# Second layer of a graph block: two pairs of batches as float16 parts, and one Z copy moved

## What was changed

Pairs 4 and 6 (the fifth and seventh) leave `y_full`. GpSimd scales and shifts their first half in place, ScalarE rectifies their second half in place, VectorE rectifies the first and rounds both to float16, and GpSimd subtracts for the low part. TensorE multiplies them by float16 parts of W2 in three products. VectorE's roundings stand between the statistics of a pair and the low part of the output of the pair before. The last copy of Z out of PSUM moves from ahead of the first relu to behind the relus of the first half.

```diff
+            pool.tensor_copy(w2s[:, 0], w2t[:, :, :]).then_inc(w2_hi, 1)
+            pool.wait_ge(w2_hi, 1)
+            pool.tensor_tensor(w2s[:, 1], w2t[:, :, :], w2s[:, 0], ALU.subtract).then_inc(w2_lo, 1)
...
+            def cut_first(k, p):
+                pool.tensor_scalar(cut(p, 0), cut(p, 0), bnw[:, 4, 0:1], bnw[:, 5, 0:1], ALU.mult,
+                                   ALU.add).then_inc(y_scaled, 1)
+            def part_low(k, p, h):
+                pool.wait_ge(y_part_hi, HT * k + h + 1)
+                pool.tensor_tensor(y_split[:, k % 2, h, 1], cut(p, h), y_split[:, k % 2, h, 0],
+                                   ALU.subtract).then_inc(y_part_lo, 1)
...
-                for n, (b, h, k) in enumerate(Z_LAST if last else Z_TURNS):
+                for n, (b, h, k) in enumerate(Z_LAST[:-1] if last else Z_TURNS):
...
                 relu(1, h, 0, 2 * N).then_inc(y_full_ready, 2)
-            for p in range(2, PAIRS):
-                hidden(p)
-                out_high(p - 2)
-            out_high(PAIRS - 2)
+                if h == 0:
+                    act.wait_ge(bank_read, U_OUT)
+                    b_last, h_last, k_last = Z_LAST[-1]
+                    act.activation(z_all[:, h_last, ...], banks[:, k_last, :], ACT.Copy).then_inc(act_read, 1)
...
+            hidden(2)
+            hidden(3)
+            cut_second(4)
+            out_high(0)
+            hidden(5)
+            out_high(1)
+            cut_second(6)
+            out_high(2)
+            hidden(7)
+            for p in range(3, PAIRS - 1):
+                out_high(p)
             out_high(PAIRS - 1)
...
+            def part_high(k, h):
+                p = SPLIT_PAIRS[k]
+                if h == 0:
+                    dve.wait_ge(y_scaled, k + 1)
+                    dve.tensor_scalar(cut(p, 0), cut(p, 0), 0.0, None, ALU.max).then_inc(y_cut0, 1)
+                dve.wait_ge((y_cut0, y_cut1)[h], k + 1)
+                dve.tensor_copy(y_split[:, k % 2, h, 0], cut(p, h)).then_inc(y_part_hi, 1)
+
+            part_high(0, 0)
             for n in range(2):
                 out_stats(n)
             for p in range(1, PAIRS - 1):
                 for n in (2 * p, 2 * p + 1):
                     out_stats(n)
+                if p <= 3:
+                    part_high(p // HT, p % HT)
                 out_low(p - 1)
...
+                if p in SPLIT_PAIRS:
+                    q = SPLIT_PAIRS.index(p)
+                    pe.wait_ge(w2_lo, 1)
+                    for i, (part, h, k) in enumerate(((0, 0, 0), (0, 0, 1), (0, 1, 0), (0, 1, 1), (1, 0, 0), (1, 1, 0))):
+                        if n % 2 == 0 and k == 0:
+                            pe.wait_ge(y_part_lo if part else y_part_hi, q * HT + h + 1)
+                        mm = pe.matmul(banks[:, (HALF + n) % NB, :], w2s[:, k, h, :],
+                                       y_split[:, q % 2, h, part, n % 2 * N:(n % 2 + 1) * N], start=(i == 0),
+                                       stop=(i == 5))
```

More of the change, by code:

```diff
@@ L332, in resnorm_kernel @@
         y_full = s01[:, :, :, :].rearrange("p k t c -> p (k t c)").rearrange("p (q h n) -> p q h n", q=2, h=HT)
+        y_split = m_pow[:, 0:2].rearrange("p q h t m -> p q (h t m)").rearrange("p q (h k n) -> p q h k n", h=HT, k=2)
+        w2s = m_pow[:, 2].rearrange("p h t m -> p (h t m)")[:, 0:2 * HT * D].rearrange("p (k h d) -> p k h d", k=2, h=HT)
         y_fin = feats[:, 0:2].rearrange("p i b h n -> p (i b h n)").bitcast(F32).rearrange(
@@ L405, in resnorm_kernel @@
         y_full_ready = sem("y_full_ready")
+        w2_hi = sem("w2_hi")
+        w2_lo = sem("w2_lo")
+        y_scaled = sem("y_scaled")
+        y_cut0 = sem("y_cut0")
+        y_cut1 = sem("y_cut1")
+        y_part_hi = sem("y_part_hi")
+        y_part_lo = sem("y_part_lo")
         o_hi = sem("o_hi")
@@ L501, in resnorm_kernel, with cut @@
         FIN_DONE = {p: max(n for n, step in enumerate(FIN_STEPS) if step[0] == p) + 1 for p in range(PAIRS)}
+        SPLIT_PAIRS = (4, 6)
+        WHOLE_PAIRS = tuple(p for p in range(PAIRS) if p not in SPLIT_PAIRS)
+        def cut(p, h):
+            return z_all[:, h, p * 2 * N:(p + 1) * 2 * N]
         def out_place(n, b):
@@ L644, in _ @@
                 pool.tensor_tensor(bnw[:, 1, h:h + 1], bnw[:, 0, h:h + 1], half[:, 0:1], ALU.pow).then_inc(bn_rstd, 1)
+            def cut_first(k, p):
[5 more added lines that the diff above has]
+                                   ALU.subtract).then_inc(y_part_lo, 1)
+            pool.wait_ge(affine_ready, 1)
+            for k, p in enumerate(SPLIT_PAIRS):
+                g, left = p * 2 // GB, ACT_PER - (GB * HT - 2)
+                pool.wait_ge(act_read, ACT_SETUP + g * ACT_PER + left if g == G - 1 else ACT_SETUP + (g + 1) * ACT_PER)
+                cut_first(k, p)
+            for k, p in enumerate(SPLIT_PAIRS):
+                for h in range(HT):
+                    part_low(k, p, h)
             pool.wait_ge(bn_var, HT + 1)
@@ L836, in relu @@
             def relu(p, h, a, e):
-                return act.activation(y_full[:, p % 2, h, a:e], z_all[:, h, p * 2 * N + a:p * 2 * N + e], ACT.Relu,
+                return act.activation(y_full[:, WHOLE_PAIRS.index(p) % 2, h, a:e], z_all[:, h, p * 2 * N + a:p * 2 * N + e], ACT.Relu,
                                       scale=bnw[:, 4, h:h + 1], bias=bnw[:, 5, h:h + 1])
             def hidden(p):
-                if p >= 2:
-                    act.wait_ge(matmuls_done, U_OUT + 2 * (p - 2) + 2)
+                i = WHOLE_PAIRS.index(p)
+                if i >= 2:
+                    act.wait_ge(matmuls_done, U_OUT + 2 * WHOLE_PAIRS[i - 2] + 2)
                 for h in range(HT):
@@ L850, in out_high @@
                 act.activation(o_split[:, p, 0, :], out_banks(p), ACT.Copy, scale=X_SCALE / Z_SCALE).then_inc(o_hi, 1)
-            act.wait_ge(act_read, ACT_SETUP + G * ACT_PER)
+            act.wait_ge(act_read, ACT_SETUP + G * ACT_PER - 1)
             act.wait_ge(affine_ready, 1)
@@ L859, in _, with cut_second @@
                 relu(1, h, 0, 2 * N).then_inc(y_full_ready, 2)
-            for p in range(2, PAIRS):
-                hidden(p)
-                out_high(p - 2)
-            out_high(PAIRS - 2)
+                if h == 0:
+                    act.wait_ge(bank_read, U_OUT)
+                    b_last, h_last, k_last = Z_LAST[-1]
+                    act.activation(z_all[:, h_last, ((G - 1) * GB + b_last) * N:((G - 1) * GB + b_last + 1) * N],
+                                   banks[:, k_last, :], ACT.Copy).then_inc(act_read, 1)
+            act.wait_ge(act_read, ACT_SETUP + G * ACT_PER)
+            def cut_second(p):
+                act.activation(cut(p, 1), cut(p, 1), ACT.Relu, scale=bnw[:, 4, 1:2],
+                               bias=bnw[:, 5, 1:2]).then_inc(y_cut1, 1)
+            hidden(2)
[9 more added lines that the diff above has]
+                out_high(p)
             out_high(PAIRS - 1)
@@ L1372, in _ @@
             dve.memset(shift_rows, 0.0)
+            def part_high(k, h):
+                p = SPLIT_PAIRS[k]
+                if k >= 2:
+                    dve.wait_ge(matmuls_done, U_OUT + 2 * SPLIT_PAIRS[k - 2] + 2)
+                if h == 0:
[4 more added lines that the diff above has]
+            part_high(0, 0)
             for n in range(2):
@@ L1840, in _ @@
             keep_warm(9)
-            pe.wait_ge(act_read, ACT_SETUP + G * ACT_PER)
             for h in range(HT):
@@ L1851, in _ @@
                         mm.then_inc(matmuls_done, 1)
+            pe.wait_ge(act_read, ACT_SETUP + G * ACT_PER)
             for n in range(4, B):
@@ L1857, in _ @@
                     pe.wait_ge(o_saved, p - PLACES + 1)
+                if p in SPLIT_PAIRS:
[7 more added lines that the diff above has]
+                                       stop=(i == 5))
+                    mm.then_inc(matmuls_done, 1)
+                    continue
+                i = WHOLE_PAIRS.index(p)
                 for h in range(HT):
                     if n % 2 == 0:
-                        pe.wait_ge(y_full_ready, p * 2 * HT + 2 * (h + 1))
+                        pe.wait_ge(y_full_ready, i * 2 * HT + 2 * (h + 1))
                     mm = pe.matmul(banks[:, (HALF + n) % NB, :], w2t[:, h, :],
-                                   y_full[:, p % 2, h, n % 2 * N:(n % 2 + 1) * N], start=(h == 0), stop=(h == HT - 1))
+                                   y_full[:, i % 2, h, n % 2 * N:(n % 2 + 1) * N], start=(h == 0), stop=(h == HT - 1))
                 mm.then_inc(matmuls_done, 1)
```

## What the kernel has to compute

```python
agg = einsum('nm,bmd->bnd', A_hat, features)
h   = relu(batchnorm(agg @ W1.T + b1, g1, be1))   # 256 hidden columns
out = batchnorm(h @ W2.T + b2, g2, be2)           # 128 columns
x   = layernorm(x + out)
```

## The kernel as it stood

| what | value |
|---|---|
| time, median of 3 runs (lowest, highest) | 415.06 us (414.94, 415.13) |
| the profiled execution: its own time | 414.49 us |
| the profiled execution: its span | 412.7 us |
| busy share of the span: TensorE, VectorE, ScalarE, GpSimd | 97%, 76%, 51%, 39% |
| the chain of waits: ten float16 matmuls of 512 columns at 381.46 us (L1867) | 2.16 us |
| windows: busy of TensorE, VectorE, ScalarE in 365 to 370 us | 5.00, 3.88, 5.00 us |

### Its profile

The page is one execution under the profiler, slowest core; times in us unless marked ns, Lnnn a source line. Parts: engine busy times, 40 slices in busy tenths (PEclk is TensorE's granted clock), DMA queues, the critical chain, the costliest instruction groups (busy, mean ns, idle before and its releaser), DMA issues.

```text
span 412.7 us, 9416 instructions
## 1 busy us (share of the span) xinstructions
PE 401.1 (97%) x3831; PEld 300.4 (73%) x3831; DVE 314.4 (76%) x810; ACT 212.2 (51%) x421; POOL 161.4 (39%) x163
## 2 busy tenths in 40 slices
PE   8999999999999999999999999999999999899991
PEld 5555549999468999964899998468999964344671
DVE  7986788999596577786777588596668776478994
ACT  6534645533893331269534033882331277897295
POOL 1008845453743622155354123544522262000374
PEclk9999999999999999999999999999999999999997
DMA  6520000003062000302800003080000003900067
GB/s 189 116 41 2 1 0 3 2 2 103 1 177 30 2 2 2 102 3 76 129 2 2 3 2 103 0 203 2 2 3 2 2 2 118 392 0 0 2 200 209
DMA packets 35927, 23.01 MB, mean 56 GB/s; under 512 B 17311, under 2 KB 34350, under 8 KB 34862
## 3 DMA queue, kind: packets, MB, share of 16 engines
q1 hardware_dynamic: 35460, 22.23, 19.5%
q10 hardware_dynamic: 426, 0.20, 0.2%
HBM read 9.84 MB, written 8.39 MB: 44 GB/s over the span
## 4 chain that ended last, share of the span: by engine, by line
PE 94%; DVE 2%; ACT 2%; issue 1%; POOL 0%; ACTq 0%
PE banks L1445 23%; PE banks L1447 23%; PE banks L1446 23%; PE banks L1810 7%; PE banks L1861 5%; PE banks L1815 3%; PE banks L1875 2%; PE banks L1848 2%; ACT feats L871 1%; PE banks L1867 1%; DVE stats L1332 1%; PE banks L1457 1%; PE banks L1493 1%; PE banks L1888 0%; PE banks L1558 0%
## 5 line engine op out<-in xcount | busy, mean ns | idle before, releaser
L1445 PE MATMUL banks<-coef,feats 128*128 128x128 f16 x576 | 97.1, 219 | 0.0
L1446 PE MATMUL banks<-coef,feats 128*128 128x128 f16 x576 | 97.1, 219 | 0.0
L1447 PE MATMUL banks<-coef,feats 128*128 128x128 f16 x576 | 97.1, 219 | 0.0
L592 POOL TENSOR_TENSOR s_x<-s,s_x 128x512 f16<-128x512 f32 x24 | 31.0, 1293 | 73.4 <-ACT s_x L779 50.1
L1445 PEld LDWEIGHTS banks<-coef,feats 128*128 128x128 f16 x576 | 56.4, 98 | 0.2
L1446 PEld LDWEIGHTS banks<-coef,feats 128*128 128x128 f16 x576 | 56.4, 98 | 0.1
L1447 PEld LDWEIGHTS banks<-coef,feats 128*128 128x128 f16 x576 | 56.4, 98 | 0.0
L812 ACT ACTIVATE s<-s,shift,rstd 128x128 f32<-128x128 f32 x64 | 27.8, 482 | 38.4 <-POOL shift L563 38.3
L1156 DVE SCALAR_TENSOR_TENSOR s<-banks,s 128x512 f32<-128x512 f32 x64 | 42.2, 687 | 7.0 <-PE banks L1447 6.1
L610 POOL TENSOR_TENSOR feats<-x_all,feats 128x512 f16<-128x512 f32 x24 | 27.5, 1158 | 31.1 <-ACT feats L765 30.7
L1156 DVE SCALAR_TENSOR_TENSOR x_all<-banks,x_all 128x512 f32<-128x512 f32 x42 | 27.7, 689 | 13.8 <-PE banks L1447 13.3
(11 more groups left out here) (278 smaller groups left out, 1076.1 us busy)
## 6 DMA issues: line engine op xcount, KB each, us to landing
s<-in_x SPq DMA_DIRECT2D x16, 256.0 KB, 3.7
x_kept<-s_x SPq DMA_DIRECT2D x4, 1024.0 KB, 4.5
x_all<-x_kept SPq DMA_DIRECT2D x4, 1024.0 KB, 7.8
out<-feats SPq DMA_DIRECT2D x15, 256.0 KB, 2.8
z_all<-in_adj SPq DMA_DIRECT2D x4, 256.0 KB, 3.4
z_all<-in_L_gnn_W SPq DMA_DIRECT2D x2, 128.0 KB, 3.5
out<-feats ACTq DMA_DIRECT2D x1, 128.0 KB, 3.1
out<-feats SPq DMA_DIRECT2D x1, 128.0 KB, 3.5
```

Of the source, the lines that this page charges most:

```text
L592: pool.tensor_tensor(split_block(q, 1), blocks[q], split_block(q, 0), ALU.subtract).then_inc(b_lo, 1)
L1445: pe.matmul(dst, sta[0], mov[0], start=first, stop=False)
L1446: pe.matmul(dst, sta[0], mov[1], start=False, stop=False)
L1447: return pe.matmul(dst, sta[1], mov[0], start=False, stop=last)
```

## Measured

The kernel needs nearly the same time, 0.25% more.

The changed kernel takes 415.98 us (median of 15 runs, 415.68 to 416.52) where the kernel before takes 415.06 us (median of 15 runs). The ratio is 1.0025 with a 95% interval of 1.0018 to 1.0032: 0.7 to 1.3 us slower. The profiled execution took 416.16 us and has a span of 414.4 us.

A forecast was written before the change was run, and what follows sets the result against it. The prediction took VectorE to bound the second layer: 18.5 us of gapless work from 365.25 us puts the last aggregate at 383.8 instead of 382.25 us, shifting the rest by 1.5 us, to 416.5 us, range 415.2 to 418.2.

The forecast's parts named there:

- VectorE as the new bound: Second layer: VectorE, given six new 1024-column operations, has no gap from its first eviction at 365.25 us on.
- TensorE's saving of 1.7 us: Second layer, four split batches: six float16 matmuls (1.30 us) replace two float32 ones (1.73 us) per batch, saving 1.7 us.
- The Z copy's gain: Ahead of the first relu: the 0.60 us Z copy leaves the path, so that relu starts about 0.5 us earlier.
- The sum of VectorE's work, 18.5 us: VectorE from 365.25 us to the last aggregate: evictions, statistics, roundings with a wait, and the early aggregate, 18.5 us.
- the twelve statistics: VectorE's queue behind the first eviction's start: twelve statistics at 0.65 us each, 7.8 us.
- The evictions: VectorE's queue from 365.25 us: seven output evictions at 1.14 us each with overlapped starts, 8.0 us.
- the roundings: VectorE's queue from 365.25 us: three roundings and a wait between them, 2.0 us.
- the start: VectorE's first eviction: after ScalarE's five wide relus (to 364.25 us) and 1.00 us output copy, at 365.25 us.
- the forecast 1.5 us: End of the second layer: last aggregate at 383.8 us instead of 382.25, shifting everything behind it by 1.5 us.
- The other way that the prediction named: Second layer: roundings run in VectorE's gaps, TensorE stays the bound, 413.2 us; faster by over 0.2% had chance 0.12.

## Afterwards

### Why the prediction was right

The prediction was 416.5 us with VectorE as the new bound; 415.98 us was measured, inside its range, and the direction holds. The margin is narrow: the prediction gave 0.65 to slower by over 0.2% and 0.23 to a time within 0.2%, and the measured 0.25% has an interval of 0.18% to 0.32%, which reaches into both.

Below, "the stretch" runs from VectorE's aggregate of the first half of Z, ahead of the second layer, to the last aggregate of the second layer. Pairs are counted from 0.

- **Main cause of the outcome.** VectorE's queue became the bound of the second layer, and the stretch grew by 1.08 us, from 33.05 to 34.13. VectorE now works without a gap from its first output eviction to the last aggregate; before, TensorE worked without a gap there and VectorE waited for it. Two things fill VectorE's time. Its first eviction starts 16.20 us behind the first aggregate instead of 13.14, 3.06 us later, because ScalarE's copy of pair 0, which releases it, now stands behind three more wide relus (it starts at 15.16 us instead of 12.10). And between that eviction and the last aggregate VectorE has 1.91 us of new rectifying and rounding (0.60 + 0.02 + 0.69 + 0.60). Against these 4.97 us stand 3.89 us that it had to spare before: 19.91 us of time for old work that takes 17.93 - 1.91 = 16.02 us when nothing waits. The balance 3.06 + 1.91 - 3.89 = 1.08 us adds up by construction, since the 3.89 us are worked out from the same two traces. Read by themselves, the trace of before has seven waits of VectorE there, 3.18 us together; the rest is mostly overlap that a wait prevents (a statistics takes 0.70 us ahead of a wait, and 0.61 us when the next operation follows at once).
- **What bears the cause out.** With the Z copy's move alone the kernel took 414.54 us beside 414.86 us of before, so that part cost nothing. With four of the six float16 products left out it took 415.88 us, unchanged, so TensorE doesn't set the end. With GpSimd's low parts cut to 8 columns it took 416.04 us, unchanged too; and when in that kernel the first two pairs were copied and evicted ahead of pair 4's second half, it took 414.61 us, so the late start is a cost. With VectorE's work for pair 6 cut to 8 columns the stretch was 0.55 us shorter, so the added work is one as well.
- **TensorE's saving of 1.7 us is lost.** As forecast. TensorE waited 0.36 us for VectorE ahead of pair 5, started its last pair at 377.07 us of the span and then waited 1.04 us more for an eviction ahead of the next stage.
- **The Z copy's gain.** The prediction gave the first relu 0.5 us. It starts 0.36 us earlier, and with the copy moved alone the stretch was 0.33 us shorter: the forecast used most of the copy's time, but the relu then waits for VectorE's chain of small operations, which ends 0.1 us before it starts. In the full change this only brings VectorE's late start forward.
- **The sum of VectorE's work, 18.5 us, was 0.6 us too large.** It measured 17.93 us. The mis-sized term is the twelve statistics, 7.8 us in the forecast and 7.3 in the chain of waits: back to back they follow one another at 0.61 us, though one alone takes 0.69. The evictions (forecast 8.0, measured 7.97) and the roundings (2.0 and 1.91) were right, and so was the start (forecast 16.05 us behind the first aggregate, measured 16.20). With 0.57 us less work and 0.15 us more delay the forecast 1.5 us becomes the 1.08 us of the traces; the medians show 0.92 us.
- **The other way that the prediction named**, roundings in VectorE's gaps and TensorE still the bound, was priced at 413.2 us. By the prediction's own two savings, 1.7 and 0.5 us, it would have been 412.9 us; nothing else hangs on that.
- **What the prediction didn't see.** VectorE had a second limit right beside it: with its work for pair 6 cut to 8 columns the kernel took 415.38 us, not the 414.4 that the removed 1.65 us would give, as ScalarE's order then held the path until 374.5 us of the span. And it was luck that the roundings kept their price, for the prediction doesn't look at GpSimd: the one at 372.01 us starts 0.04 us behind the end of a subtraction on GpSimd (369.84 + 2.13 = 371.97). In another order two of them took 2.50 and 1.62 us, and the kernel took 416.92 us.

### What to carry to other kernels

Work taken off the busiest engine pays only as far as the next one has slack: count the time that this engine has to spare in the stretch (3.9 us here) against the work and the delay that the change gives it (5.0 us), and look at the engine behind it too (here ScalarE, half a microsecond away). Each queue works in program order: three wide relus put ahead of a copy that had not changed itself delayed the first eviction, and with it all of VectorE's later work, by 3.06 us. What frees banks is worth trying ahead of what is needed only later. Before moving a VectorE copy or rounding in SBUF, look at what GpSimd does at that time.

### What the runs showed of the hardware

VectorE's roundings within SBUF and GpSimd's operations held each other up. A rounding of 1024 columns took VectorE 0.69 us alone. With the outputs of the first two pairs evicted ahead of pair 4's second half, two roundings fell beside GpSimd's subtractions and took 2.50 and 1.62 us; both end 0.54 us after the subtraction, and GpSimd was held up likewise: the first of these two subtractions took 2.51 us beside a VectorE tensor_scalar, and the others 2.13 us. In the changed kernel the same is seen where it costs nothing: GpSimd's scaling of 1024 columns took 1.20 us once and 1.96 us beside VectorE's rectifying, and VectorE's rounding beside it took 1.49 us, again ending 0.54 us after it. Even an operation of one column with two inputs in SBUF took VectorE 1.01 us beside the first scaling instead of 0.21, and ended with it at 354.87 us. An eviction of VectorE from PSUM, with one operand in SBUF, was not touched: 1.23 us at 366.01 us, wholly beside a subtraction (365.88 to 368.01), as against 1.22 us in the kernel before, where GpSimd was idle then.

The Trainium skill, "SBUF — State Buffer", section "Who interferes with whom", has this as a rule: whichever of a VectorE copy, cast or tensor_scalar in its two-port mode and a GpSimd instruction issues first gets the shared pair of ports for the whole instruction, and the other blocks fully; a VectorE instruction with at most one SBUF input outside those modes is not concerned. The traces agree on both counts, with the 2.50 us rounding and the 1.23 us eviction. One pair is less plain: GpSimd's second scaling starts at about 354.9 us, ahead of VectorE's rectifying (355.20 us), and yet it is the scaling that was long (1.96 us) and the rectifying that was not (0.62 us).
